# The first mixture of experts of a small language-model tower as one loop, from row load to the rows normed for attention

## The diff under test

The closed passes `layer_norm`, `router`, `top_two` and `gate_parts` ahead of the experts' loop and the `layer_norm` and `move` behind it are gone. Their work is done in the experts' loop, sequence by sequence. In the slot of sequence k the loop now also fetches the rows of k+5, sums and centres k+4, scales k+3, turns and scores k+2, makes the gates of k+1; and for attention it sums and centres k-2, and scales and stores k-3. It has 39 slots (-4 to 34) where it had 34 (-1 to 32). `lower`, `probabilities`, `pick_best` and `combine` are the steps of `top_two` for one sequence (128x16 elements where they were 128x512), on VectorE with two exponentials on ScalarE; `part` is `gate_parts` for one sequence, in six operations on GpSimd. Turned tokens, scores and turned gates share one PSUM bank (`ps_t`); the turning of the gates, which was in two pieces early in the slot, is one piece near its end. `centre` and `scale` are one GpSimd operation on 128x256 each, `sums` one VectorE reduction of 128x256. ScalarE's table set is loaded once ahead of the loop.

```diff
-            load(nc, "ffn_gate_w", [(gw[0:D, :], w["L0_ffn_gW"]), (gw[D:D + 1, :], row(w["L0_ffn_gb"]))])
-            layer_norm(nc, "ln_e", H, T, 1e-5)
-            router(nc, w, "ffn", T, xT, {"logits": logits, "weights": gw}, E0)
-            top_two(nc, w, "ffn_top", logits, comb, E0, True)
-            gate_parts(nc, "ffn_parts", comb, gates, E0, True)
...
+def expert_ffn(nc, w, H, scr):
...
+        FIRST = -4
+        pipe = Slots(4, FIRST, 4, SEQS - 8, SEQS + 3)
...
+            def fetch(i, k):
+                sp.dma_start(H[:, rows_of(i, k), :], scr["H2"][:, rows_of(i, k), :]).then_inc(h_in[k % 4], 16)
+            def slot(i, k):
+                if live(i, k + 5):
+                    wait(sp, meant, slots_to(i, k - 1))
+                    sp.sem_inc(passed, 1)
+                    fetch(i, k + 5)
+                if live(i, k - 3):
+                    wait(sp, afters, through(i, k - 3))
+                    sp.sem_inc(passed, 1)
+                    sp.dma_start(scr["rows"][:, rows_of(i, k - 3), :], after[(k - 3) % 2][:]).then_inc(rows_stored[(k - 3) % 2], 16)
...
+            def slot(i, k):
+                wait(pool, rooted, slots_to(i, k) + 1)
+                if live(i, k + 3):
+                    wait(pool, x_turned, before(i, k + 2))
+                    scale(i, k, 0, tokens[(k + 3) % 2], normed)
+                if live(i, k - 3):
+                    wait(pool, rows_stored[(k - 3) % 2], (before(i, k - 3) // 2 if isinstance(i, int) else i * 2 + (k - 3) // 2) * 16)
+                    scale(i, k, 1, after[(k - 3) % 2], afters)
+                if live(i, k + 4):
+                    centre(i, k, 0, k + 4)
+                if live(i, k - 2):
+                    centre(i, k, 1, k - 2)
+                if live(i, k + 1):
+                    part(i, k + 1)
...
+            def turn_x(i, k):
+                wait(pe, normed, through(i, k))
+                wait(pe, gT_ready, before(i, k - 1))
+                wait(pe, logits_ready, before(i, k))
+                pe.sem_inc(passed, 1)
+                for c in range(C):
+                    last = nc.tensor.transpose(ps_t[0:D, c * P:(c + 1) * P], tokens[k % 2][:, c, :], w["ident"][:])
+                last.then_inc(x_turned, 1)
+            def score(i, k):
+                wait(pe, x_ready, through(i, k))
+                pe.sem_inc(passed, 1)
+                for c in range(C):
+                    last = nc.tensor.matmul(ps_l[:, c, :], x[k % 4][0:D, c * P:(c + 1) * P], route[:],
+                                            start=True, stop=True)
+                last.then_inc(scored, 1)
...
+            def turn_gates(i, k):
+                wait(pe, parted, through(i, k))
+                wait(pe, logits_ready, through(i, k + 1))
+                wait(pe, gT_ready, before(i, k))
+                pe.sem_inc(passed, 1)
...
+            def slot(i, k):
+                if live(i, k):
+                    layer_1(i, k, 0)
+                    spread_gates(i, k, 0)
+                if live(i, k - 1):
+                    output_halves(i, k - 1)
+                if live(i, k + 2):
+                    turn_x(i, k + 2)
+                if live(i, k):
+                    layer_1(i, k, 2)
+                    layer_2(i, k, 0)
+                if live(i, k - 1):
+                    output(i, k - 1, 0)
+                if live(i, k):
+                    layer_1(i, k, E0)
+                if live(i, k + 2):
+                    score(i, k + 2)
+                if live(i, k - 1):
+                    output(i, k - 1, 1)
+                if live(i, k):
+                    layer_2(i, k, 1)
+                if live(i, k - 1):
+                    output(i, k - 1, 2)
+                if live(i, k):
+                    spread_gates(i, k, 1)
+                if live(i, k - 1):
+                    output(i, k - 1, 3)
+                if live(i, k + 1):
+                    turn_gates(i, k + 1)
+                if live(i, k):
+                    layer_2(i, k, 2)
+            pe.wait_ge(ready, past(READY))
+            pipe.run(pe, slot)
...
+            def roots(i, k):
+                n = slots_to(i, k)
+                wait(act, spread_out, n)
+                wait(act, normed, before(i, k + 3))
+                wait(act, afters, before(i, k - 3))
+                nc.scalar.activation(rstd[:], var[(k - 1) % 2][:], ACT.Ln, scale=1.0 / D, bias=eps[:]).then_inc(rooting, 1)
+                wait(act, rooting, n + 1)
+                nc.scalar.activation(rstd[:], rstd[:], ACT.Exp, scale=-0.5).then_inc(rooted, 1)
+            def square(i, k):
+                wait(act, moved, before(i, k + 5) + through(i, k - 2))
+                wait(act, spread_out, slots_to(i, k))
...
+            def slot(i, k):
+                if live(i, k):
+                    act_1(i, k, 0)
+                    act_1(i, k, 1)
+                roots(i, k)
+                if live(i, k + 1):
+                    power(i, k + 1)
+                if live(i, k - 1):
+                    wait(act, halved, through(i, k - 1))
+                    wait(act, out_done, before(i, k - 1))
+                    nc.scalar.activation(halves[:], ps_e[:], ACT.Copy).then_inc(halves_ready, 1)
+                if live(i, k + 2):
+                    x_out(i, k + 2)
+                if live(i, k):
+                    for step, n in ((act_1, 2), (act_1, 3), (act_2, 0), (act_1, E0)):
+                        step(i, k, n)
+                if live(i, k + 1):
+                    gap_power(i, k + 1)
+                square(i, k)
+                if live(i, k):
+                    act_2(i, k, 1)
+                    act_2(i, k, 2)
+                if live(i, k + 1):
+                    wait(act, gT_ready, through(i, k + 1))
+                    wait(act, spread, before(i, k) * 2)
+                    nc.scalar.activation(gb[(k + 1) % 2][:], gT[(k + 1) % 2][:], ACT.Copy).then_inc(gb_ready, 1)
...
+            def slot(i, k):
+                if live(i, k + 1):
+                    lower(i, k + 1)
+                wait(vec, meant, slots_to(i, k))
+                if live(i, k + 4):
+                    m = (k + 4) % 4
+                    wait(vec, h_in[m], (pipe.round_of(i, k + 4) + 1) * 16)
+                    vec.sem_inc(passed, 1)
+                    sums(i, k, 0, k + 4)
+                if live(i, k - 2):
+                    wait(vec, added, through(i, k - 2))
+                    vec.sem_inc(passed, 1)
+                    sums(i, k, 1, k - 2)
+                wait(vec, totaled, before(i, k + 5) + through(i, k - 2))
+                wait(vec, moved, before(i, k + 4) + before(i, k - 2))
+                vec.tensor_scalar(minus_mean[:], total[:], -1.0 / D, None, ALU.mult).then_inc(meant, 1)
+                if live(i, k + 1):
+                    probabilities(i, k + 1)
+                    pick_best(i, k + 1, 0)
+                    pick_best(i, k + 1, 1)
+                if live(i, k):
+                    gate(i, k, 0)
+                if live(i, k + 2):
+                    wait(vec, scored, through(i, k + 2))
+                    vec.tensor_tensor(logits[k % 2][:], ps_l, route_b[:].unsqueeze(1).to_broadcast([P, C, E0]),
+                                      ALU.add).then_inc(logits_ready, 1)
+                if live(i, k + 1):
+                    combine(i, k + 1)
+                wait(vec, squared, slots_to(i, k) + 1)
+                wait(vec, rooting, slots_to(i, k))
+                vec.tensor_reduce(var[k % 2][:], squares[:], AX.X, ALU.add).then_inc(spread_out, 1)
+                if live(i, k):
+                    gate(i, k, 1)
+                if live(i, k + 1):
+                    wait(vec, turned, through(i, k + 1))
+                    wait(vec, halved, before(i, k))
+                    nc.vector.tensor_copy(gT[(k + 1) % 2][:], ps_t[0:GATE_ROWS, :]).then_inc(gT_ready, 1)
+                if live(i, k - 1):
...
-    with ExitStack() as ctx:
-        T = ctx.enter_context(nc.sbuf_tensor("attn_T", [P, G, D], F32))
-        layer_norm(nc, "ln_a", H, T, 1e-5)
-        move(nc, "attn_rows", rows_scr, T[:])
...
-        load(nc, "mixed", [(H[:, 0:G // 2, :], scr["H2"][:, 0:G // 2, :]), (H[:, G // 2:, :], scr["H2"][:, G // 2:, :])])
-        expert_ffn(nc, w, H)
+        expert_ffn(nc, w, H, scr)
...
-        edge_attention(nc, w, H, minus_mean, var)
+        edge_attention(nc, w, H, scr["rows"], minus_mean, var)
```

More of the change, by code:

```diff
@@ L1403, in _, with centre @@
         @block.gpsimd
         def _(pool):
[L1405 to L1408, removed]
+            def centre(i, k, half, seq):
+                part = slice(half * C, (half + 1) * C)
+                if half == 0 or not live(i, k + 4):
+                    wait(pool, meant, slots_to(i, k) + 1)
+                    wait(pool, squared, slots_to(i, k) - 1)
+                    wait(pool, normed, before(i, k + 3))
+                    wait(pool, afters, before(i, k - 3))
+                pool.sem_inc(passed, 1)
```

(164 more changed lines are left out.)

360 lines of the change are left out of this document (112 added, 248 removed).

## The program it belongs to

```python
h = h + _L0_ffn_ref(_layernorm(h, axis=-1), ...)
h = h + _L1_attn_ref(_layernorm(h, axis=-1), ...)

def _L0_ffn_ref(x, ...):
    all_out = _experts_mlp(x, eW1, eb1, eW2, eb2, eW3, eb3)     # 4 experts, 64-128-64-64
    shared = _shared_mlp(x, sW1, sb1, sW2, sb2, sW3, sb3)       # 64-64-128-64
    gates = jax.nn.softmax(x @ gW + gb, axis=-1)
    topv, topi = jax.lax.top_k(gates, TOPK)                     # 2 of 4
    topw = jax.nn.softmax(topv, axis=-1)
    sel = jnp.take_along_axis(all_out, topi[:, :, None, :], axis=-1)
    return shared + jnp.sum(sel * topw[:, :, None, :], axis=-1)
```

## Baseline

| what | value |
| --- | --- |
| time, median of 3 | 6015.31 us (6013.04 to 6017.69) |
| the profiled execution's own time | 6016.82 us |
| its span in the profile | 6014.6 us |
| busy: TensorE matmuls (PE), VectorE (DVE), ScalarE (ACT), GpSimd (POOL) | 76%, 79%, 67%, 60% |
| mean granted TensorE clock | 0.928 of full speed |

### One profiled run, no edit

One profiled execution on the slowest core, in us unless ns is written; L12 is line 12 of the kernel. 1 busy time (PEld: TensorE's weight loads), 2 busy tenths in 40 slices (PEclk: granted clock), 3 DMA queues, 4 the chain that ended last, 5 costly groups with the idle time before them and its releaser, 6 DMA issues. The chain is left out here.

```text
span 6014.6 us, 71959 instructions
## 1 busy us (share of the span) xinstructions
PE 4557.1 (76%) x16963; PEld 2036.5 (34%) x16963; DVE 4722.0 (79%) x4777; ACT 4037.9 (67%) x5220; POOL 3605.1 (60%) x2071
## 2 busy tenths in 40 slices
PE   8900755688777887788777877775796499999799
PEld 5600211233333333333333333334232133333244
DVE  6778558999999999999999999934223577878466
ACT  2211667888888888888888888833454177777654
POOL 4413448999999999999999999940000100000032
PEclk9999878999999999999999999985898599999899
DMA  3400553332333323333333323310000232333100
GB/s 63 63 32 11 192 196 127 111 108 97 112 117 105 112 100 114 114 105 103 110 116 110 105 100 113 100 51 11 4 0 1 80 79 73 84 74 78 25 13 16
DMA packets 196816, 500.24 MB, mean 83 GB/s; under 512 B 49847, under 2 KB 85840, under 8 KB 190872
## 3 DMA queue, kind: packets, MB, share of 16 engines
q1 hardware_dynamic: 185480, 482.07, 25.0%
q0 software_dynamic: 6272, 9.98, 1.5%
q10 hardware_dynamic: 4732, 4.60, 0.2%
HBM read 395.07 MB, written 101.47 MB: 83 GB/s over the span
## 5 line engine op out<-in xcount | busy, mean ns | idle before, releaser
L1214 POOL TENSOR_TENSOR scan_hg<-scan_h,scan_guard 128x1024 f32<-128x1024 f32 x768 | 1800.1, 2357 | 39.8 <-DVE scan_h L1295 9.8
L1295 DVE TENSOR_TENSOR_SCAN scan_h<-scan_decay,scan_ps_b 128x1024 f32<-128x1024 f32 x768 | 1750.4, 2279 | 26.0
L961 PE MATMUL scan_ps_y<-scan_ch,ident 128*128 128x512 f32 x3072 | 1507.4, 615 | 25.4 <-issue 13.9
L1221 POOL TENSOR_TENSOR scan_ch<-scan_hg,scan_c_rows 128x1024 f32<-128x1024 f32 x512 | 1207.1, 2358 | 0.0
L1188 ACT ACTIVATE scan_guard<-scan_after,scan_bias,scan_A 128x1024 f32<-128x1024 f32 x768 | 918.5, 1235 | 306.9 <-POOL scan_hg L1214 303.4
L931 PE MATMUL scan_ps_b<-scan_bc,scan_sel 96*128 96x512 bf16 x1536 | 476.2, 392 | 698.2 <-DVE scan_h L1295 629.7
L1289 DVE TENSOR_TENSOR scan_ps_b<-scan_du,scan_ps_b 128x1024 f32<-128x1024 f32 x768 | 924.8, 1204 | 8.7 <-PE scan_ps_b L931 5.8
L1182 ACT ACTIVATE scan_decay<-scan_delta,scan_A 128x1022 f32<-128x1022 f32 x768 | 829.1, 1138 | 79.8 <-DVE scan_h L1295 67.0
L961 PEld LDWEIGHTS scan_ps_y<-scan_ch,ident 128*128 128x128 f32 x3072 | 602.9, 197 | 563.1 <-issue 461.3
L2251 DVE TENSOR_REDUCE attn_peaks<-attn_ps_row 128x2 f32<-128x1024 f32 x512 | 622.2, 1223 | 202.3 <-PE attn_ps_row L2056 191.0
L2202 ACT ACTIVATE attn_probs<-attn_ps_col 128x512 f32<-128x512 f32 x1024 | 552.7, 592 | 221.8 <-PE attn_ps_col L2066 210.2
(11 more groups left out here) (376 smaller groups left out, 6901.2 us busy)
## 6 DMA issues: line engine op xcount, KB each, us to landing
scan_c_rows<-scratch_c SPq DMA_DIRECT2D x512, 512.0 KB, 3.7
scratch_q<-attn_parts SPq DMA_DIRECT2D x96, 192.0 KB, 3.0
attn_qs<-scratch_q SPq DMA_DIRECT2D x32, 576.0 KB
attn_ks<-scratch_k SPq DMA_DIRECT2D x96, 192.0 KB
scratch_bc<-pre_parts SPq DMA_DIRECT2D x16, 576.0 KB
target<-in_L_attn_edge_index SPq DMA_DIRECT2D x32, 256.0 KB, 3.4
scratch_u<-pre_u SPq DMA_DIRECT2D x16, 512.0 KB, 2.7
scratch_gate<-pre_gate SPq DMA_DIRECT2D x16, 512.0 KB, 3.4
```

The lines of the kernel that those rows point to most:

```text
L961: last = nc.tensor.matmul(ps_y[:, q, :], w["ident"][:], ch[n % LAG][:, q, :], start=n == 0, stop=n == DST - 1)
L1214: nc.gpsimd.tensor_tensor(hg_of(n)[:], h[n % H_RING][:], guard[n % RING][:], ALU.mult).then_inc(multiplied, 1)
L1221: nc.gpsimd.tensor_tensor(ch[n % LAG][:], hg_of(n)[:], c_rows[c_slot(n)][:], ALU.mult).then_inc(pool_weighted, 1)
L1295: vec.tensor_tensor_scan(h[n % H_RING][:].rearrange("p s t -> p (s t)"), decay[n % RING][:].rearrange("p s t -> p (s t)"), ps_b[n % 2][:]. ...
```

## On the chip

Run time went down by 2.1%.

The changed kernel takes 5887.09 us (5885.75 to 5890.42, 4 runs) against 6016.5 us (6013.04 to 6020.36, 4 runs): a ratio of 0.9786, 95% interval 0.9772 to 0.98, 129 us less. The profiled executions give spans of 6014.6 and 5884.9 us, 129.7 us apart, and can be laid side by side stretch by stretch.

What follows compares the result with a forecast made beforehand. The prediction took the experts' loop to be bound by TensorE. Removed passes -243 us, set-up +20 and the longer loop +126 (500 where 374 stood) gave -97 us: 5918 us, between 5868 and 5972.

Steps and rivals of the forecast that it cites:

- passes over all tokens: Ahead of the experts' loop and behind the edge bias: closed passes of 188 and 55 us, together 243, are removed.
- Set-up ahead of the loop: Between scan and experts' loop: the end of the scan's block, clears and one load of weights stay, estimated 20 us.
- the 25 small operations: VectorE in the loop: about 25 more operations, a fifth of a microsecond each, some 9 us in all, not setting the pace.
- TensorE's moved work: Experts' loop, per sequence: eight score weight loads 1.1 us, four turns 0.7 to 0.9; 11.7 us becomes at least 13.5.
- The wait for the next sequence's gates: Near the end of TensorE's slot: the turn waits about 1 us for the chain through ScalarE, VectorE and GpSimd.
- the forecast's slot: Experts' loop: 14.4 us a slot, 461 us for 32 slots.
- Fill and drain: Experts' loop: the seven slots that fill and drain take about 39 us.
- the 55 us behind the edge bias: From the edge bias's end to attention's first memset: second norm and its store, 55 us, counted as removed whole.
- a ring of waits between the engines' fixed orders: Experts' loop: waits close a ring in each slot, over 17.5 us; at 18.5 the kernel takes about 6050; slower: 0.06.

## Review

### Why the prediction was right, and where it was not

The forecast was 5918 us, 5868 to 5972, and faster; measured were 5887.09 us, 31 us below the forecast.

The main cause of the gain is the one that was named: passes over all tokens, on which everything behind them waited, are gone from the serial path. From the scan's end to the experts' loop 188.1 us became 17.4, from the edge bias to attention 55.2 became 2.8: 223 us less. The loop that now does their work takes 104 us more (480.7 against 376.3). With the second half of the change alone undone (the norm and store for attention closed again) the kernel took 5934.26 us, the stretch ahead of attention was 53.6 us again, and the loop's slot stayed at 14.05 us: that half cost nothing in the slot. The first half was not undone in a run; it is read from the two traces.

- Set-up ahead of the loop: 20 us forecast, 17.4 measured.
- The forecast had the loop bound by TensorE, so that its moved work is paid in full and that of the other engines is not. This holds in part. VectorE's and ScalarE's busy times rose to 8.5 us of a 14.05 us slot (some 9 was forecast, though the 25 small operations that it names make 5 us on top of the 2.4 before), and neither busy time set the slot's length. But the changed slot was set by the chain of the gates, and TensorE waited for it: with 0.66 us of its score products left out, slots at full clock were 13.95 us long, and the wait took up what was saved. Only with the chain shortened did TensorE's work count: of the same 0.66 us, 0.43 came off the slot.
- The price of TensorE's moved work was mis-sized: 1.8 us a slot was forecast, from weight loads and transpositions in the second mixture. With the wait for the gates taken away (ScalarE's second exponential of the gates and VectorE's combine, which weights the picks by it, moved forward), the slot was 12.90 us against 11.59 in the kernel before, so turns and scores cost 1.31 us. Their own records add up to 1.6 us, but TensorE's busy time in a slot rose by 1.3 (11.1 to 12.4): part of them runs beside other products.
- The wait for the next sequence's gates was forecast at about 1 us and measured at 0.97. The forecast named the chain, from ScalarE's second exponential through VectorE and GpSimd to the turn, but had no working for the size, so that the near match is partly luck. Moving the second exponential and the combine forward, and nothing else, took the slot from 14.05 to 12.90 us and the kernel to 5849.0 us, which shows that the wait stood on the path and came from the places of these two in their engines' orders: the exponential stood behind two activations that it did not need, the combine behind an addition that waits for the next scores. The two were not moved one at a time.
- So the forecast's slot was 11.7, 1.8 and some 0.9, 14.4 us; the measured one is 11.59, 1.31 and the 1.15 that moving the chain gave back, 14.05. Fill and drain were mis-sized as well: 480.7 - 32 x 14.05 = 31 us, not 39. Together the loop came out 19 us shorter than forecast.
- Two small terms were forecast at nothing: of the 55 us behind the edge bias 2.8 stayed, and the stretch with the edge bias grew by 2.6.
- Of the remaining difference between the profiled executions, 13.6 us lie in stages that the change does not touch (6.4 ahead of it, 7.2 behind it). Over the six traces, all with the same code there, the scan's last addition starts between 4039.9 and 4049.5 us, and attention, from its first memset to the set-up of the second mixture, takes 1007.8 to 1027.0 us. So such an amount is within what these stages vary; the forecast had it at nothing, and no cause is claimed.
- What the prediction did not see: how near the slot was to a lower clock. In the changed kernel TensorE waited 1.74 us for the gates in one slot while the loop filled, its granted clock was 0.52 soon after (4096 to 4100 us), and 16.8 us passed until the next turn of the gates; from 4100 us on the clock was 1.00. With three of the four score products left out, TensorE waited 1.6 us for the gates in place of 0.97, its granted clock in the loop fell to 0.78 to 0.96, and the kernel took 5926.05 us, 39 more than with all products. With the same products left out and the wait taken away the clock was 1.00 and the kernel took 5845.19 us. The forecast's strongest way to a slower kernel was a ring of waits between the engines' fixed orders, with slots of over 17.5 us, and did not come; the traces show that a shorter wait is enough to lengthen some slots to 16.9 us, through the clock.

### What to carry to other kernels

A closed pass on which everything behind it waits cost its whole length here, and the same work inside the loop cost what it added to the loop's slot: 1.31 us of TensorE's time and a wait of about 1 us, and 26 us more of fill and drain. Price the two against each other from the rows of the loop. Then look in the merged loop for operations of a long chain between engines that stand late in an engine's fixed order though their input is ready: here 2.4 us passed between the ready input and the exponential, and moving it together with the combine behind it was worth 38 us. Cutting work ahead of a wait can make it worse: here the wait grew from 0.97 to 1.6 us when 0.66 us of products were cut, and TensorE's clock fell behind it in many slots.

### What the runs showed of the hardware

- TensorE's clock followed what the engine did, and busy time alone did not say how. In the closed router it was granted 0.50 (1.2 GHz) for 90 us of transpositions and score products in which it counted as busy 94% of the time; in the experts' loop that followed it was at 0.75 over the first 10 us and then at 1.00. In the merged loop the same transpositions and products, between the experts' own, ran at 1.00. A wait of 0.97 us in each slot left the clock at 1.00, and one of 1.6 us, in the kernel with three of four score products left out, was followed by a fall in many slots, not in each (to 0.50 from 4268 to 4274 us). The Trainium skill's page "TensorE: Matmul & The Clock Gate", Part 1, lists two states, 1.2 and 2.4 GHz, and says that "the default state is throttled, and activity releases the throttle". The first agrees with these traces: the same pair of products took 1.02 us at a granted clock of 1.00 and 1.88 at 0.50. The second does not agree with the router's 90 us, if busy time is taken for activity.
- Two-input operations of VectorE took longer while GpSimd's 128x256 operations ran. In one slot of the changed kernel the same product with the preferences (128x16) took 0.54 us at 4298.18, beside GpSimd's centring at 4298.07, and 0.17 us at 4299.94, with GpSimd idle; the reduction at 4297.60, during GpSimd's scaling, took its usual 0.17 us. The Trainium skill's page "SBUF — State Buffer", section "Who interferes with whom", says that a VectorE instruction with two inputs in SBUF contends with a GpSimd instruction that reads SBUF, and that a reduction does not; these rows agree. It cost nothing here: the gap of the two best gates, which these operations lead to, was ready at 4300.59, and ScalarE took it up only at 4303.01.
